# Graph and expert kernel: split inputs copied into PSUM, two linear banks, one-hots built chunk by chunk from an SBUF pattern

## Chip, cores and metric

The kernel runs on one core of one Trainium2 chip. The metric is device time in microseconds, the median of three runs.

## Reference

Two relational graph layers (2,500 nodes, 256 features, 8 edge types, 42,500 edges sorted by destination) are followed by a mixture of two experts.

```python
def _rgcn_layer(x, W, self_w, b, src, dst, edge_type, num_nodes):
    xW = jnp.einsum('ni,rio->rno', x, W)
    msg = xW[edge_type, src]
    agg = jax.ops.segment_sum(msg, dst, num_segments=num_nodes)
    return agg + x @ self_w + b
...
h = relu(_rgcn_layer(layernorm(x), W1, self_w1, b1, ...))
x = x + _rgcn_layer(h, W2, self_w2, b2, ...)
z = layernorm(x)
# router: softmax of mean(z) @ Wr + br, scaled by capacity, the two best of 8 experts, weights w_e
y = sum over the two experts of w_e * (gelu(z @ W1[e] + b1[e]) @ W2[e] + b2[e])
out = layernorm(y + z) * gamma + beta + x
```

## The kernel before

The edges are cut into 333 chunks of 128. For each chunk and layer GpSimd issues one indirect DMA that gathers 128 source rows (an f16 high part and an f16 low part, 512 values) into a ring of 16 slots. TensorE multiplies them by a one-hot of 96 columns (12 destinations times 8 types), which VectorE makes four chunks at a time, and VectorE adds the product from PSUM into an SBUF accumulator. When the 128 nodes of a tile are complete, ScalarE writes the high f16 part and VectorE the low part ("split"), ScalarE clears the slot, and TensorE does the 56 matmuls of the linear part, spread over nine chunks. Layer 2 starts when all 20 tiles of layer 1 are stored; the experts start when all of layer 2 is done. Each engine runs its program in order, and a gather waits only for the matmuls of the chunk 16 before it.

Of the kernel before, what the change touches and what calls it, by code (L numbers as in the profile page):

```python
# [46 lines left out]
SR = 4  # L47
# [10 lines left out]
LIN_PIECES = 9  # L58
LIN_N = 2 + 3 * KT + 3 * NB
XG = [(0, 4), (4, 8), (8, 12), (12, 16), (16, 20)]  # L60
LB = [(0, 8), (8, 16), (16, 20)]
CONV = 3
WC = NW // CONV
# [19 lines left out]
FIRST = [min(c for c in range(NCH) if high(c) + WIN - 1 >= P * t) for t in range(NT)]  # L83
LINAT = []
for _t in range(NT):
    LINAT.append(max(READY[_t] + 4, LINAT[-1] + LIN_PIECES + 1 if LINAT else 0))
SPLITAT = [s - 2 for s in LINAT]
SELFAT = [s - 3 for s in LINAT]
ENDAT = [s + LIN_PIECES for s in LINAT]
XFAT = [s + 23 for s in LINAT]  # L90
STEPS = XFAT[-1] + 1
# [6 lines left out]
def fast_self_use(L, t):  # L98
    return t if L == 0 else NT + max(2 * t - 1, 0)


def fast_xf_use(t):
    return NT + min(2 * t + 2, 2 * NT - 1)
# [6 lines left out]
def general_xf_use(t):  # L110
    return NT + 2 * t + 1


def program(nc, x, src, dst, etype, gW, gS, gB, Wr, br, W1, b1, W2, b2, gamma, beta, out):
# [5 lines left out]
    with ctx:  # L120
# [19 lines left out]
        hf = sb("hf", [P, 2, D])  # L140
        ident = sb("ident", [P, P])
        ident16 = sb("ident16", [P, P], F16)
        pattern = sb("pattern", [P, SC])
# [22 lines left out]
        plin = ctx.enter_context(nc.psum_tensor("plin", [P, 512], F32))  # L166
        ptr = ctx.enter_context(nc.psum_tensor("ptr", [P, 512], F32))
        pbase = ctx.enter_context(nc.psum_tensor("pbase", [P, 512], F32))
        pmisc = ctx.enter_context(nc.psum_tensor("pmisc", [P, 512], F32))
# [35 lines left out]
        cleared = sem("cleared")  # L205
        split_hi = sem("split_hi")
# [9 lines left out]
        tail = sem("tail")  # L216
        xh_hi = sem("xh_hi")
# [4 lines left out]
        gen_key = sem("gen_key")  # L222
        gen_now = sem("gen_now")
# [60 lines left out]
        ln_cols = hf[:, :, :].rearrange("p b d -> p (b d)")  # L284
# [167 lines left out]
        def _(eng):  # L452
# [65 lines left out]
            for t in range(NT):  # L518
                m = rows_of(t)
                eng.wait_ge(tail, TAIL_N * (t + 1))  # L520
                eng.tensor_tensor(xs[0:m, t, :], xs[0:m, t, :], bet[0:m, :], ALU.add).then_inc(beta_added, 1)

            for q in range(FGROUPS):
                n = FG if q < FGROUPS - 1 else N - FG * q
                for k in range(2 * FT):
                    eng.wait_ge(high_ready, 2 * FT * q + k + 1)
                    eng.tensor_tensor(hid[:, q % 2, k, 1, 0:n], g32[k % HR][:, 0:n], hid[:, q % 2, k, 0, 0:n],  # L527
                                      ALU.subtract).then_inc(low_ready, 1)

        @block.scalar  # L530
        def _(eng):
# [19 lines left out]

            def convert_high(L, i):
                eng.wait_ge(w_in[L], 32)
                eng.activation(W16[L][:, WC * i:WC * (i + 1), 0, :], Wraw[:, WC * i:WC * (i + 1), :], ACT.Copy,
                               scale=WSCALE).then_inc(w_hi, 1)
# [9 lines left out]
            def split_high(L, t, h):  # L565
                T, m = L * NT + t, rows_of(t)
                if T >= 2:
                    eng.wait_ge(lin_done, T - 1)
                eng.activation(stage[:, T % 2, 0, h * R:(h + 1) * R, 0:m], agg_tile(t, h, m),  # L569
                               ACT.Copy).then_inc(split_hi, 1)  # L570

            def clear(L, t):
                T = L * NT + t
                eng.wait_ge(split_lo, KT * (T + 1))
# [5 lines left out]
            def relu_rows(t):  # L580
                m = rows_of(t)
                eng.wait_ge(lin_done, t + 1)
                if t >= 2:
                    eng.wait_ge(h_lo, t - 1)
                eng.activation(hf[0:m, t % 2, :], plin[0:m, 0:D], ACT.Relu, scale=1.0 / WSCALE).then_inc(h_f, 1)  # L585
                eng.wait_ge(h_f, t + 1)
                eng.activation(h_rows[0:m, t, 0:D], hf[0:m, t % 2, :], ACT.Copy).then_inc(h_hi, 1)

            def xf_high(t):
                m = rows_of(t)  # L590
                eng.wait_ge(tail, TAIL_N * (t + 1))
                if t >= 2:
                    eng.wait_ge(xfT_ready, t - 1)
                eng.activation(xh[0:m, t % 2, 0:D], xfr[0:m, t, :], ACT.Copy).then_inc(xh_hi, 1)
# [13 lines left out]
            with eng.If(bad == 0):  # L608
                for L in range(2):
                    for c in range(STEPS):  # L610
                        if L == 0 and c in (8, 10, 12):
                            convert_high(0, (c - 8) // 2)
                        if L == 0 and c in (60, 64, 68):
                            if c == 60:
                                eng.wait_ge(chunk_add, c)
                            convert_high(1, (c - 60) // 4)
# [10 lines left out]
                        if c in LINAT:  # L627
                            t = at(LINAT, c)
# [9 lines left out]
            with eng.Else():  # L638
                for L in range(2):
                    for i in range(CONV):  # L640
                        convert_high(L, i)
                for T in range(2 * NT):
                    L, t = T // NT, T % NT
                    eng.wait_ge(gen_mm, (T + 1) * NCH)
                    for h in range(KT):
                        for b in range(2):
                            s = P * (t % RT) + b * (P // 2)
                            ins = eng.activation(agg[:, h, :, s:s + P // 2], pchunk[2 * h + b][:, :].rearrange(
# [28 lines left out]
            for q in range(FGROUPS):  # L677
                n = FG if q < FGROUPS - 1 else N - FG * q
                for k in range(2 * FT):
# [5 lines left out]
                    eng.activation(g32[k % HR][:, 0:n], pchunk[k % SR][:, 0:n], ACT.Gelu, bias=b1T[:, k:k + 1],  # L685
# [5 lines left out]
        def _(eng):  # L691
# [8 lines left out]
            for j in range(ROWS):  # L700
                ins = eng.transpose(plin[0:1, j * P:(j + 1) * P], emin[:, j:j + 1], ident[:, :])
# [6 lines left out]
            def turn_self(L, t, use):  # L708
                m = rows_of(t)
                rows = ln_rows if L == 0 else h_rows  # L710
                if use > 0:
                    eng.wait_ge(selfT_ready, selfs_until(L, t))
                    if L == 1:
                        eng.wait_ge(xfT_ready, xfs_until(use))
# [7 lines left out]
            def selfs_until(L, t):  # L722
                return L * NT + t

            def xfs_until(use):
                return xf_before[use]

            def products(L, t, k0, k1):
                T, m = L * NT + t, rows_of(t)
                b = T % 2  # L730
                acc = plin[0:m, 0:D]
                for k in range(k0, k1):
                    if k < 2:
                        if k == 0:
                            if L == 0:
                                if t == 0:
                                    eng.wait_ge(gb_lo, 1)
                                else:
                                    eng.wait_ge(h_f, t)
                            elif t == 0:  # L740
                                eng.wait_ge(h_f, NT)
                            else:
                                eng.wait_ge(tail, TAIL_N * (t - 1) + 1)
                            if t == 0:
                                eng.wait_ge(w_lo, CONV * (L + 1))
                        eng.matmul(acc, ones16[0:1, 0:m], gb16[0:1, L, k, :], start=(k == 0), stop=False)  # L746
# [5 lines left out]
                    else:  # L752
                        i = k - 2 - 3 * KT
                        (h, r), (sx, sw) = (i // 3 // R, i // 3 % R), PAIRS[i % 3]
                        if r == 0 and i % 3 == 0:
                            eng.wait_ge(split_lo, KT * T + h + 1)
# [5 lines left out]
            def turn_xf(t, selfs):  # L762
                m = rows_of(t)
                eng.wait_ge(xh_lo, t + 1)
                eng.wait_ge(selfT_ready, selfs)
                if t > 0:
                    eng.wait_ge(xfT_ready, t)
# [7 lines left out]
            with eng.If(bad == 0):  # L775
                xf_before = {fast_self_use(1, t): max(t - 1, 0) for t in range(NT)}
                for L in range(2):
                    for c in range(STEPS):
# [14 lines left out]
                        if c in SELFAT:  # L793
                            t = at(SELFAT, c)
                            turn_self(L, t, fast_self_use(L, t))
# [4 lines left out]
                        if L == 1 and c in XFAT:  # L800
                            t = at(XFAT, c)
                            turn_xf(t, NT + min(t + 2, NT))
            with eng.Else():
                xf_before = {general_self_use(1, t): t for t in range(NT)}
                eng.matmul(pbase[:, 0:NCH], ones[0:1, :], base_f[0:1, 0:NCH], start=True, stop=True).then_inc(gen_base, 1)

                def chunk(first, last):
                    for h in range(KT):
                        for b in range(2):
                            for part in range(2):  # L810
                                ins = eng.matmul(pchunk[2 * h + b][:, :],
# [4 lines left out]
                for T in range(2 * NT):  # L816
# [22 lines left out]
            for k in range(KT):  # L839
                ins = eng.matmul(pmisc[0:1, 0:NE], sumc[:, k:k + 1], WrT[:, k, :], start=(k == 0), stop=(k == KT - 1))  # L840
            ins.then_inc(route_pe, 1)
            eng.wait_ge(route, ROUTE_WEIGHTS)
            eng.matmul(pmisc[:, 0:2], ones[0:1, :], lg[:, 2:4], start=True, stop=True).then_inc(route_pe, 1)

            ybank = [plin, ptr, pbase, pmisc]

            def up(q):
                n = FG if q < FGROUPS - 1 else N - FG * q
                for k in range(2 * FT):
# [3 lines left out]
                    if 2 * FT * q + k >= SR:  # L853
                        eng.wait_ge(gelu_done, 2 * FT * q + k - SR + 1)
                    i = 0
                    for sw, sx in PAIRS:
                        for h in range(KT):
                            ins = eng.matmul(pchunk[k % SR][:, 0:n], w1s[:, e, sw, h, f * P:(f + 1) * P],  # L858
# [30 lines left out]
        def _(eng):  # L889
# [26 lines left out]
            step(eng.tensor_copy(pattern[:, :], pattern_i[:, :]))  # L916
# [25 lines left out]
            eng.memset(ln_mv[:, NT - 1, :], 1.0).then_inc(ln_stats_in, 1)  # L942
# [39 lines left out]
            eng.tensor_copy(base_f, plin[0:1, 0:ROWS * P])  # L982
            step(eng.tensor_copy(base_row[:, :], plin[0:1, 0:ROWS * P]))
# [9 lines left out]

            def convert_low(L, i):
                eng.wait_ge(w_hi, CONV * L + i + 1)
                eng.scalar_tensor_tensor(out=W16[L][:, WC * i:WC * (i + 1), 1, :], in0=Wraw[:, WC * i:WC * (i + 1), :],
                                         scalar=WSCALE, in1=W16[L][:, WC * i:WC * (i + 1), 0, :], op0=ALU.mult,
                                         op1=ALU.subtract).then_inc(w_lo, 1)

            def split_low(L, t, h):  # L1000
                T, m = L * NT + t, rows_of(t)
                eng.wait_ge(split_hi, KT * T + h + 1)
                eng.tensor_tensor(stage[:, T % 2, 1, h * R:(h + 1) * R, 0:m], agg_tile(t, h, m),  # L1003
                                  stage[:, T % 2, 0, h * R:(h + 1) * R, 0:m], ALU.subtract).then_inc(split_lo, 1)

            def h_low(t):
                m = rows_of(t)
                eng.wait_ge(h_hi, t + 1)
                eng.tensor_tensor(h_rows[0:m, t, D:2 * D], hf[0:m, t % 2, :], h_rows[0:m, t, 0:D],
                                  ALU.subtract).then_inc(h_lo, 1)  # L1010

            def tile_tail(t, part):
# [3 lines left out]
                if part == 0:  # L1016
# [3 lines left out]
                    eng.scalar_tensor_tensor(out=xs[0:m, t, :], in0=plin[0:m, 0:D], scalar=1.0 / WSCALE,  # L1020
# [11 lines left out]
            def xf_low(t):  # L1032
                m = rows_of(t)
# [235 lines left out]
```

## Times and profile before

| | before |
|---|---|
| median of three runs | 1110.31 us (1108.41 to 1110.42) |
| profiled execution, its own time | 1105.19 us |
| span of the profile | 1103.4 us |
| busy PE / DVE / ACT / POOL | 704.3 / 607.7 / 296.3 / 763.4 us |
| chain that ended last, by engine | POOL 37%, PE 27%, DMA 17%, issue 13%, DVE 4% |
| mean granted TensorE clock | 0.774 |

PE is TensorE, DVE VectorE, ACT ScalarE, POOL GpSimd. Busy time is an instruction's own time, and the chain is followed back from the last instruction to what released each step. "issue" is time in which an engine waited for nothing that the profile shows. The span runs from the first to the last instruction.

### The profile page before, as it was taken

Reading aid. Unit: us, or ns where it says so; the run is one execution under the profiler, and the core shown is the slowest. Engines: PE = TensorE matmul, PEld = TensorE weight load, DVE = VectorE, ACT = ScalarE, POOL = GpSimd, SP = SyncE. Lnnn points to the kernel's source line nnn. Section 1 sums busy time; section 2 is a strip of 40 time slices with the busy share of each in tenths; the row PEclk is TensorE's granted clock in tenths of the full one; section 3 lists DMA queues with packets and bytes.
Section 4 is the critical chain, followed back from the end, with each engine's and each line's share of the span. In section 5 each row is a group of like instructions: output and inputs, shape, how many; then the busy total and the mean of one; then the engine's idle time right before and its main releaser. Section 6 shows DMA issues by size and latency. Waiting matters only on the chain.

```text
span 1103.4 us, 17073 instructions
## 1 busy us (share of the span) xinstructions
PE 704.3 (64%) x5881; PEld 491.8 (45%) x5881; DVE 607.7 (55%) x1580; ACT 296.3 (27%) x509; POOL 763.4 (69%) x769
## 2 busy tenths in 40 slices
PE   0137665676667666774476667656766677649996
PEld 0125444454445544453254445544544445425665
DVE  6645454544454444431455664656555655539786
ACT  5302321322122122221112232223222321236550
POOL 4577777777777777743777777777777777817450
PEclk9998777678666776676577666876787668769998
DMA  4653333333333333321333333333333333120001
GB/s 127 213 179 101 102 100 110 106 107 105 111 107 103 106 107 112 98 77 46 100 101 101 101 101 103 100 105 98 99 105 101 101 101 99 47 88 2 20 20 56
DMA packets 51561, 106.63 MB, mean 97 GB/s; under 512 B 11981, under 2 KB 30156, under 8 KB 51468
## 3 DMA queue, kind: packets, MB, share of 16 engines
q0 software_dynamic: 31968, 87.34, 27.5%
q1 hardware_dynamic: 17972, 16.60, 4.7%
q10 hardware_dynamic: 1528, 1.51, 0.4%
q8 instruction: 51, 0.84, 0.3%
q14 instruction: 42, 0.34, 0.1%
HBM read 97.72 MB, written 7.68 MB: 96 GB/s over the span
## 4 chain that ended last, share of the span: by engine, by line
POOL 37%; PE 27%; DMA 17%; issue 13%; DVE 4%; ACT 1%; SPq 1%; DVEq 0%; POOLq 0%; ACTq 0%
POOL ring L492 37%; PE plin L757 10%; DMA ring<-h,idx 8%; DMA ring<-lnx,idx 7%; PE pchunk L789 5%; PE pchunk L858 4%; PE plin L751 3%; PE pmisc L875 1%; PE plin L875 1%; PE pbase L875 1%; PE ptr L875 1%; PE plin L746 1%; DMA xs<-in_x 1%; DMA ring<-in_L_ffn_b 1%; DVE hf L921 0%
## 5 line engine op out<-in xcount | busy, mean ns | idle before, releaser
L789 PE MATMUL pchunk<-onehot,ring 128*128 128x96 f16 x2664 | 283.1, 244 | 328.4 <-DMA ring<-lnx,idx 170.2
L1071 DVE TENSOR_TENSOR agg<-agg,pchunk 128x192 f32 x666 | 235.8, 354 | 403.5 <-PE pchunk L789 384.8
L492 POOL DMA_INDIRECT ring<-h,idx x333 | 335.0, 1006 | 127.2 <-issue 85.6
L492 POOL DMA_INDIRECT ring<-lnx,idx x333 | 342.3, 1028 | 109.2 <-issue 85.7
L789 PEld LDWEIGHTS pchunk<-onehot,ring 128*128 128x128 f16 x2664 | 186.0, 116 | 444.8 <-DMA ring<-lnx,idx 221.3
L757 PE MATMUL plin<-W,stage 128*128 128x256 f16 (+1 forms) x1920 | 303.1, 304 | 0.0
L757 PEld LDWEIGHTS plin<-W,stage 128*128 128x128 f16 (+1 forms) x1920 | 198.0, 111 | 33.2
L562 ACT ACTIVATE selfT<-ptr 128x512 f16<-128x512 f32 (+1 forms) x40 | 23.5, 587 | 346.5 <-PE ptr L718 346.5
L1003 DVE TENSOR_TENSOR stage<-agg,stage 128x1024 f16<-128x1024 f32 (+1 forms) x80 | 96.8, 1212 | 24.3 <-ACT stage L569 24.1
L1047 DVE TENSOR_TENSOR onehot<-pattern,keyT 128x384 f16<-128x384 f32 x168 | 92.1, 550 | 0.4 <-issue 0.4
L576 ACT ACTIVATE agg<-small 128x2048 f32<-128x2048 f32 x36 | 69.0, 1918 | 75.9 <-DVE stage L1003 75.9
L527 POOL TENSOR_TENSOR agg<-ring,agg 128x512 f16<-128x512 f32 (+1 forms) x40 | 51.5, 1308 | 49.3 <-ACT agg L688 47.8
L569 ACT ACTIVATE stage<-agg 128x1024 f16<-128x1024 f32 (+1 forms) x80 | 78.2, 1029 | 0.0
L751 PE MATMUL plin<-W,selfT 128*128 128x256 f16 (+1 forms) x240 | 65.4, 412 | 0.0
L858 PE MATMUL pchunk<-turned,W 128*128 128x512 f16 (+1 forms) x240 | 52.9, 380 | 5.4 <-DVE W L1175 3.9
L602 ACT ACTIVATE turned<-ptr 128x128 f16<-128x128 f32 (+1 forms) x80 | 20.8, 274 | 116.1 <-PE ptr L771 116.1
L585 ACT ACTIVATE hf<-plin 128x256 f32<-128x256 f32 (+1 forms) x20 | 7.6, 382 | 157.4 <-PE plin L757 157.4
L858 PEld LDWEIGHTS pchunk<-turned,W 128*128 128x128 f16 x240 | 23.5, 99 | 32.4 <-issue 5.0
L685 ACT ACTIVATE ring<-pchunk,small 128x512 f32<-128x512 f32 (+1 forms) x40 | 27.0, 675 | 34.0 <-PE pchunk L858 32.8
L751 PEld LDWEIGHTS plin<-W,selfT 128*128 128x128 f16 (+1 forms) x240 | 26.3, 134 | 21.0 <-issue 16.1
L746 PE MATMUL plin<-gb,ones 1*128 1x256 f16 (+1 forms) x80 | 23.9, 400 | 5.5 <-ACT hf L585 3.2
L688 ACT ACTIVATE agg<-ring 128x512 f16<-128x512 f32 (+1 forms) x40 | 24.8, 620 | 1.3
(154 smaller groups left out, 500.8 us busy)
## 6 DMA issues: line engine op xcount, KB each, us to landing
ring<-lnx,idx POOLq DMA_INDIRECT x333, 2.8
ring<-h,idx POOLq DMA_INDIRECT x333, 2.8
turned<-in_L_gnn_W SPq DMA_DIRECT2D x2, 2048.0 KB, 10.0
h<-h_rows SPq DMA_DIRECT2D x19, 128.0 KB
out_rows<-ring SPq DMA_DIRECT2D x19, 128.0 KB, 1.8
lnx<-ln_rows SPq DMA_DIRECT2D x2, 1024.0 KB
xs<-in_x ACTq DMA_DIRECT2D x2, 512.0 KB, 4.9
xs<-in_x SPq DMA_DIRECT2D x2, 512.0 KB, 8.9
```

Of the source, the lines that this page charges most:

```text
L492: eng.indirect_dma_start(out=gath[g % GR], out_offset=None, in_=table[L][:, :], in_offset=bass.IndirectOffsetOnAxis(ap=idx[:, c:c + 1], ax ...
L527: eng.tensor_tensor(hid[:, q % 2, k, 1, 0:n], g32[k % HR][:, 0:n], hid[:, q % 2, k, 0, 0:n], ALU.subtract).then_inc(low_ready, 1)
L569: eng.activation(stage[:, T % 2, 0, h * R:(h + 1) * R, 0:m], agg_tile(t, h, m), ACT.Copy).then_inc(split_hi, 1)
L576: eng.activation(agg[:, :, :, s:s + P].rearrange("p h r n -> p (h r) n"), zero.rearrange("p (a b) -> p a b", a=1).to_broadcast([P, KT * R, ...
L751: eng.matmul(acc, selfT[:, b, 2 * h + sx, 0:m], W16[L][:, KT * R + h, sw, :], start=False, stop=False)
L757: ins = eng.matmul(acc, stage[:, b, sx, h * R + r, 0:m], W16[L][:, KT * r + h, sw, :], start=False, stop=(k == LIN_N - 1))
L789: ins = eng.matmul(pchunk[g % SR][:, h * SC:(h + 1) * SC], gath[s][:, part * D + h * P:part * D + (h + 1) * P], hot, start=(part == 0), st ...
L858: ins = eng.matmul(pchunk[k % SR][:, 0:n], w1s[:, e, sw, h, f * P:(f + 1) * P], xfT[:, h, sx, FG * q:FG * q + n], start=(i == 0), stop=(i ...
L875: ins = eng.matmul(ybank[i][0:mt, 0:D], hid[:, q % 2, k, sh, i * P:i * P + mt], w2s[:, k // FT, sw, k % FT, :], start=(k == 0 and sh == 0 ...
L1003: eng.tensor_tensor(stage[:, T % 2, 1, h * R:(h + 1) * R, 0:m], agg_tile(t, h, m), stage[:, T % 2, 0, h * R:(h + 1) * R, 0:m], ALU.subtrac ...
L1047: eng.tensor_tensor(onehot[:, b % NOB, 0:n, :], pattern[:, :].rearrange("p (a s) -> p a s", a=1).to_broadcast([P, n, SC]), keyT[:, OB * q: ...
L1071: eng.tensor_tensor(to, to, pchunk[g % SR][:, 0:KT * SC].rearrange("p (h r n) -> p h r n", h=KT, r=R), ALU.add).then_inc(chunk_add, 1)
```

## The change

- The low parts of the splits (aggregate, weights, rows of layer 1, rows for the experts) subtract from a copy in PSUM, no longer from SBUF. ScalarE makes that copy. For the aggregate and the weights it goes through one bank, `phi`, 512 values at a time, handed back and forth between ScalarE and VectorE.
- The linear part alternates between two PSUM banks, and the ring of banks for the chunk products has three in place of four.
- The one-hots of four chunks are four instructions, each comparing the pattern with one column of keys as a scalar operand.
- The clear of a tile comes three steps after its split, the weights are converted in nine pieces per layer in place of three, and the additions of beta go between the groups of the expert stage on GpSimd.

```diff
-SR = 4
+SR = 3
-CONV = 3
-WC = NW // CONV
+WC = 2
+CONV = NW // WC
...
+CLEARAT = [s + 3 for s in SPLITAT[:-3]] + [NCH + STEP for STEP in (60, 61, 62)]
...
 def split_high(L, t, h):        # scalar
     eng.activation(stage[:, T % 2, 0, h * R:(h + 1) * R, 0:m], agg_tile(t, h, m),
                    ACT.Copy).then_inc(split_hi, 1)
+    if t < LAST:
+        for j in range(2):
+            take_phi(split_lo, 2 * (KT * T + h) + j + 1)
+            eng.activation(phi[:, :].rearrange("p (r n) -> p r n", r=R // 2),
+                           agg_tile(t, h, m)[:, R // 2 * j:R // 2 * (j + 1), :], ACT.Copy).then_inc(phi_full, 1)
...
 def split_low(L, t, h):         # vector
     eng.wait_ge(split_hi, KT * T + h + 1)
-    eng.tensor_tensor(stage[:, T % 2, 1, h * R:(h + 1) * R, 0:m], agg_tile(t, h, m),
-                      stage[:, T % 2, 0, h * R:(h + 1) * R, 0:m], ALU.subtract).then_inc(split_lo, 1)
...
+    for j in range(2):
+        r0, r1 = h * R + R // 2 * j, h * R + R // 2 * (j + 1)
+        phi_taken()
+        eng.tensor_tensor(stage[:, T % 2, 1, r0:r1, :], phi[:, :].rearrange("p (r n) -> p r n", r=R // 2),
+                          stage[:, T % 2, 0, r0:r1, :], ALU.subtract).then_inc(split_lo, 1)
...
 def one_hots(L, q):             # vector
-    eng.tensor_tensor(onehot[:, b % NOB, 0:n, :],
-                      pattern[:, :].rearrange("p (a s) -> p a s", a=1).to_broadcast([P, n, SC]),
-                      keyT[:, OB * q:OB * q + n].rearrange("p (a s) -> p a s", s=1).to_broadcast([P, n, SC]),
-                      ALU.is_equal).then_inc(onehot_ready, 1)
+    for j in range(n):
+        ins = eng.tensor_scalar(onehot[:, b % NOB, j, :], pattern, keyT[:, OB * q + j:OB * q + j + 1], None,
+                                ALU.is_equal)
+    ins.then_inc(onehot_ready, 1)
...
 def products(L, t, k0, k1):     # tensor
-    acc = plin[0:m, 0:D]
+    acc = plin[b][0:m, 0:D]
...
-                                    eng.wait_ge(h_f, t)
...
+                            if 2 <= T < NT + 2:
+                                eng.wait_ge(h_lo, T - 1)
```

## Rows read from the trace of the kernel before

**Rows 1.** The page's costliest groups: the gathers of each layer on GpSimd.

```profile
L492 POOL DMA_INDIRECT ring<-h,idx x333 | 335.0, 1006 | 127.2 <-issue 85.6
L492 POOL DMA_INDIRECT ring<-lnx,idx x333 | 342.3, 1028 | 109.2 <-issue 85.7
```

**Rows 2.** Timeline, layer 2, GpSimd and VectorE: start, duration (us), instruction, idle before.

```profile
704.06 1.22 DVE L1003 TENSOR_TENSOR stage<-agg,stage 128x1024 f16<-128x1024 f32 x1
704.15 1.96 POOL L492 DMA_INDIRECT ring<-h,idx  x1 [0.30 <-PE pchunk L789]
...
711.25 0.35 DVE L1071 TENSOR_TENSOR agg<-agg,pchunk 128x192 f32 x1 [0.52 <-PE pchunk L789]
711.44 0.95 POOL L492 DMA_INDIRECT ring<-h,idx  x1 [0.30 <-PE pchunk L789]
...
713.76 0.55 DVE L1047 TENSOR_TENSOR onehot<-pattern,keyT 128x384 f16<-128x384 f32 x1
713.95 1.19 POOL L492 DMA_INDIRECT ring<-h,idx  x1 [0.30 <-issue]
```

More of the change, by code:

```diff
@@ L58 @@
 LIN_PIECES = 9
+LAST = NT - 1
 LIN_N = 2 + 3 * KT + 3 * NB
@@ L61 @@
 LB = [(0, 8), (8, 16), (16, 20)]
-CONV = 3
-WC = NW // CONV
+WC = 2
+CONV = NW // WC
+PH = P * R // 2
 GSEM = 6
@@ L83 @@
 FIRST = [min(c for c in range(NCH) if high(c) + WIN - 1 >= P * t) for t in range(NT)]
+SELFAT = [s - 1 for s in READY]
+SPLITAT = [s + 2 for s in READY[:-1]] + [NCH]
 LINAT = []
 for _t in range(NT):
-    LINAT.append(max(READY[_t] + 4, LINAT[-1] + LIN_PIECES + 1 if LINAT else 0))
-SPLITAT = [s - 2 for s in LINAT]
-SELFAT = [s - 3 for s in LINAT]
+    LINAT.append(max(SPLITAT[_t] + 2, LINAT[-1] + LIN_PIECES + 1 if LINAT else 0))
+CLEARAT = [s + 3 for s in SPLITAT[:-3]] + [NCH + STEP for STEP in (60, 61, 62)]
 ENDAT = [s + LIN_PIECES for s in LINAT]
 XFAT = [s + 23 for s in LINAT]
-STEPS = XFAT[-1] + 1
+STEPS = max(XFAT[-1], CLEARAT[-1]) + 1
+CONV1 = [8 + i for i in range(CONV)]
+CONV2 = [SPLITAT[3 + i // 3] + 6 + 3 * (i % 3) for i in range(CONV)]
+PTR_SELF = [(SELFAT[_t], "self", _t) for _t in range(NT)]
+PTR_BOTH = sorted(PTR_SELF + [(XFAT[_t], "xf", _t) for _t in range(NT)])
 def at(table, c):
@@ L98, in fast_self_use, with fast_earlier @@
 def fast_self_use(L, t):
-    return t if L == 0 else NT + max(2 * t - 1, 0)
+    return t if L == 0 else NT + PTR_BOTH.index((SELFAT[t], "self", t))
 def fast_xf_use(t):
-    return NT + min(2 * t + 2, 2 * NT - 1)
+    return NT + PTR_BOTH.index((XFAT[t], "xf", t))
+def fast_earlier(use):
+    earlier = [kind for _, kind, _ in PTR_BOTH[:max(use - NT, 0)]]
+    return min(use, NT) + earlier.count("self"), earlier.count("xf")
 def general_self_use(L, t):
@@ L111, in general_xf_use, with general_earlier @@
     return NT + 2 * t + 1
+def general_earlier(use):
+    both = max(use - NT, 0)
+    return min(use, NT) + (both + 1) // 2, both // 2
 def program(nc, x, src, dst, etype, gW, gS, gB, Wr, br, W1, b1, W2, b2, gamma, beta, out):
@@ L165, in program @@
         pchunk = [ctx.enter_context(nc.psum_tensor(f"pchunk{i}", [P, 512], F32)) for i in range(SR)]
-        plin = ctx.enter_context(nc.psum_tensor("plin", [P, 512], F32))
+        plin = [ctx.enter_context(nc.psum_tensor(f"plin{i}", [P, 512], F32)) for i in range(2)]
         ptr = ctx.enter_context(nc.psum_tensor("ptr", [P, 512], F32))
-        pbase = ctx.enter_context(nc.psum_tensor("pbase", [P, 512], F32))
-        pmisc = ctx.enter_context(nc.psum_tensor("pmisc", [P, 512], F32))
+        ppat = ctx.enter_context(nc.psum_tensor("ppat", [P, 512], F32))
+        phi = ctx.enter_context(nc.psum_tensor("phi", [P, 512], F32))
+        pattern = sb("pattern", [P, SC])[:, :]
+        pbase = phi
+        banks4 = [*pchunk, ppat]
+        ybank = [*plin, ptr, phi]
         edges_in = [sem(f"edges_in{a}") for a in range(3)]
@@ L205, in program @@
         cleared = sem("cleared")
+        phi_full = sem("phi_full")
         split_hi = sem("split_hi")
@@ L216, in program @@
         tail = sem("tail")
+        xf_copy = sem("xf_copy")
         xh_hi = sem("xh_hi")
@@ L222, in program @@
         gen_key = sem("gen_key")
+        gen_pbase = sem("gen_pbase")
         gen_now = sem("gen_now")
@@ L517, in _ @@
             eng.wait_ge(ends_in, 32)
[L518 to L521, printed above, removed]
+            eng.wait_ge(tail, TAIL_N * NT)
             for q in range(FGROUPS):
@@ L528, in _ @@
                                       ALU.subtract).then_inc(low_ready, 1)
+                for t in range(4 * q, 4 * q + 4):
+                    m = rows_of(t)
+                    eng.tensor_tensor(xs[0:m, t, :], xs[0:m, t, :], bet[0:m, :], ALU.add).then_inc(beta_added, 1)
         @block.scalar
@@ L550, in _, with take_phi @@
             eng.activation(gb16[0:1, :, 0, :], gb[0:1, :, :], ACT.Copy, scale=WSCALE).then_inc(gb_hi, 1)
+            phi_last = [w_lo, 0]
+            def take_phi(reader, value):
+                if phi_last[1] > 0:
+                    eng.wait_ge(phi_last[0], phi_last[1])
+                phi_last[:] = [reader, value]
             def convert_high(L, i):
+                k0, k1 = WC * i, WC * (i + 1)
                 eng.wait_ge(w_in[L], 32)
-                eng.activation(W16[L][:, WC * i:WC * (i + 1), 0, :], Wraw[:, WC * i:WC * (i + 1), :], ACT.Copy,
-                               scale=WSCALE).then_inc(w_hi, 1)
+                eng.activation(W16[L][:, k0:k1, 0, :], Wraw[:, k0:k1, :], ACT.Copy, scale=WSCALE).then_inc(w_hi, 1)
+                take_phi(w_lo, CONV * L + i + 1)
+                eng.activation(phi[:, :].rearrange("p (k d) -> p k d", d=D), Wraw[:, k0:k1, :], ACT.Copy,
+                               scale=WSCALE).then_inc(phi_full, 1)
             def keep_self(L, t, use):
@@ L570, in split_high @@
                                ACT.Copy).then_inc(split_hi, 1)
+                if t < LAST:
[3 more added lines that the diff above has]
+                                       agg_tile(t, h, m)[:, R // 2 * j:R // 2 * (j + 1), :], ACT.Copy).then_inc(phi_full, 1)
             def clear(L, t):
                 T = L * NT + t
-                eng.wait_ge(split_lo, KT * (T + 1))
+                eng.wait_ge(split_hi, KT * (T + 1))
+                eng.wait_ge(split_lo, 2 * KT * (T + 1))
                 s = P * (t % RT)
@@ L581, in relu_rows @@
                 m = rows_of(t)
+                acc = plin[t % 2]
                 eng.wait_ge(lin_done, t + 1)
-                if t >= 2:
-                    eng.wait_ge(h_lo, t - 1)
-                eng.activation(hf[0:m, t % 2, :], plin[0:m, 0:D], ACT.Relu, scale=1.0 / WSCALE).then_inc(h_f, 1)
+                eng.activation(acc[0:m, D:2 * D], acc[0:m, 0:D], ACT.Relu, scale=1.0 / WSCALE).then_inc(h_f, 1)
                 eng.wait_ge(h_f, t + 1)
-                eng.activation(h_rows[0:m, t, 0:D], hf[0:m, t % 2, :], ACT.Copy).then_inc(h_hi, 1)
+                eng.activation(h_rows[0:m, t, 0:D], acc[0:m, D:2 * D], ACT.Copy).then_inc(h_hi, 1)
             def xf_high(t):
@@ L593, in xf_high @@
                     eng.wait_ge(xfT_ready, t - 1)
+                if t < NT - 2:
+                    eng.activation(plin[t % 2][0:m, D:2 * D], xfr[0:m, t, :], ACT.Copy).then_inc(xf_copy, 1)
                 eng.activation(xh[0:m, t % 2, 0:D], xfr[0:m, t, :], ACT.Copy).then_inc(xh_hi, 1)
@@ L610, in _ @@
                     for c in range(STEPS):
[L611 to L616, printed above, removed]
+                        if L == 0 and c in CONV1:
+                            convert_high(0, at(CONV1, c))
+                        if L == 0 and c in CONV2:
+                            convert_high(1, at(CONV2, c))
                         if c in SELFAT:
@@ L626, in _ @@
                                 split_high(L, t, h)
-                        if c in LINAT:
-                            t = at(LINAT, c)
+                        if c in CLEARAT:
+                            t = at(CLEARAT, c)
                             if L * NT + t + RT < 2 * NT:
@@ L638, in _ @@
             with eng.Else():
+                phi_last[:] = [w_lo, 0]
+                eng.wait_ge(gen_pbase, 1)
                 for L in range(2):
@@ L700, in _ @@
             for j in range(ROWS):
[L701 removed]
+                ins = eng.transpose(plin[0][0:1, j * P:(j + 1) * P], emin[:, j:j + 1], ident[:, :])
             ins.then_inc(rows_turned, 1)
@@ L706, in _, with ptr_read, turn_self @@
             bad = eng.value_load(order_bad, min_val=0, max_val=1)
-            def turn_self(L, t, use):
+            def ptr_read(selfs, xfs):
+                if selfs > 0:
+                    eng.wait_ge(selfT_ready, selfs)
+                if xfs > 0:
+                    eng.wait_ge(xfT_ready, xfs)
+            def turn_self(L, t, earlier):
                 m = rows_of(t)
                 rows = ln_rows if L == 0 else h_rows
[L711 to L714, printed above, removed]
+                ptr_read(*earlier)
                 for h in range(KT):
@@ L734, in products @@
                         if k == 0:
[L735 to L738, printed above, removed]
-                                    eng.wait_ge(h_f, t)
[L740 to L743, printed above, removed]
+                            if T == 0:
+                                eng.wait_ge(gb_lo, 1)
                             if t == 0:
                                 eng.wait_ge(w_lo, CONV * (L + 1))
+                            if 2 <= T < NT + 2:
+                                eng.wait_ge(h_lo, T - 1)
+                            elif T >= NT + 2:
+                                eng.wait_ge(tail, TAIL_N * (t - 2) + 1)
+                                eng.wait_ge(xh_lo, t - 1)
                         eng.matmul(acc, ones16[0:1, 0:m], gb16[0:1, L, k, :], start=(k == 0), stop=False)
@@ L755, in products @@
                         if r == 0 and i % 3 == 0:
-                            eng.wait_ge(split_lo, KT * T + h + 1)
+                            eng.wait_ge(split_hi, KT * T + h + 1)
+                            eng.wait_ge(split_lo, 2 * (KT * T + h + 1))
                         ins = eng.matmul(acc, stage[:, b, sx, h * R + r, 0:m], W16[L][:, KT * r + h, sw, :],
@@ L760, in products, with turn_xf @@
                             ins.then_inc(lin_done, 1)
-            def turn_xf(t, selfs):
+            def turn_xf(t, earlier):
                 m = rows_of(t)
                 eng.wait_ge(xh_lo, t + 1)
-                eng.wait_ge(selfT_ready, selfs)
-                if t > 0:
-                    eng.wait_ge(xfT_ready, t)
+                ptr_read(*earlier)
                 for h in range(KT):
@@ L775, in _ @@
             with eng.If(bad == 0):
-                xf_before = {fast_self_use(1, t): max(t - 1, 0) for t in range(NT)}
                 for L in range(2):
@@ L794, in _ @@
                             t = at(SELFAT, c)
-                            turn_self(L, t, fast_self_use(L, t))
+                            turn_self(L, t, fast_earlier(fast_self_use(L, t)))
                         for t in range(NT):
@@ L801, in _ @@
                             t = at(XFAT, c)
-                            turn_xf(t, NT + min(t + 2, NT))
+                            turn_xf(t, fast_earlier(fast_xf_use(t)))
             with eng.Else():
-                xf_before = {general_self_use(1, t): t for t in range(NT)}
                 eng.matmul(pbase[:, 0:NCH], ones[0:1, :], base_f[0:1, 0:NCH], start=True, stop=True).then_inc(gen_base, 1)
@@ L831, in _ @@
                     chunk(False, True)
-                    turn_self(L, t, general_self_use(L, t))
+                    turn_self(L, t, general_earlier(general_self_use(L, t)))
                     products(L, t, 0, LIN_N)
                     if L == 1:
-                        turn_xf(t, T + 1)
+                        turn_xf(t, general_earlier(general_xf_use(t)))
             eng.wait_ge(ffn_const_in, 32)
@@ L852, in up @@
                         eng.wait_ge(w1_ready[k // 2], 2)
-                    if 2 * FT * q + k >= SR:
-                        eng.wait_ge(gelu_done, 2 * FT * q + k - SR + 1)
+                    if 2 * FT * q + k >= 4:
+                        eng.wait_ge(gelu_done, 2 * FT * q + k - 3)
                     i = 0
@@ L915, in _ @@
             eng.tensor_scalar(ehigh, chunk_i, SLOPE, DEV, ALU.mult, ALU.add)
-            step(eng.tensor_copy(pattern[:, :], pattern_i[:, :]))
+            step(eng.tensor_copy(pattern, pattern_i[:, :]))
             eng.wait_ge(consts_v, 4)
@@ L981, in _ @@
             eng.wait_ge(rows_turned, len(blocks) + 2)
-            eng.tensor_copy(base_f, plin[0:1, 0:ROWS * P])
-            step(eng.tensor_copy(base_row[:, :], plin[0:1, 0:ROWS * P]))
+            eng.tensor_copy(base_f, plin[0][0:1, 0:ROWS * P])
+            step(eng.tensor_copy(base_row[:, :], plin[0][0:1, 0:ROWS * P]))
             step(eng.tensor_scalar(base_row[:, :], base_row[:, :], RN - 1, None, ALU.bitwise_and))
@@ L992, in _, with phi_taken @@
             bad = eng.value_load(order_bad, min_val=0, max_val=1)
+            uses = [0]
+            def phi_taken():
+                uses[0] += 1
+                eng.wait_ge(phi_full, uses[0])
             def convert_low(L, i):
+                k0, k1 = WC * i, WC * (i + 1)
+                phi_taken()
                 eng.wait_ge(w_hi, CONV * L + i + 1)
-                eng.scalar_tensor_tensor(out=W16[L][:, WC * i:WC * (i + 1), 1, :], in0=Wraw[:, WC * i:WC * (i + 1), :],
-                                         scalar=WSCALE, in1=W16[L][:, WC * i:WC * (i + 1), 0, :], op0=ALU.mult,
-                                         op1=ALU.subtract).then_inc(w_lo, 1)
+                eng.tensor_tensor(W16[L][:, k0:k1, 1, :], phi[:, :].rearrange("p (k d) -> p k d", d=D),
+                                  W16[L][:, k0:k1, 0, :], ALU.subtract).then_inc(w_lo, 1)
             def split_low(L, t, h):
@@ L1002, in split_low @@
                 eng.wait_ge(split_hi, KT * T + h + 1)
-                eng.tensor_tensor(stage[:, T % 2, 1, h * R:(h + 1) * R, 0:m], agg_tile(t, h, m),
-                                  stage[:, T % 2, 0, h * R:(h + 1) * R, 0:m], ALU.subtract).then_inc(split_lo, 1)
+                if t == LAST:
+                    eng.tensor_tensor(stage[:, T % 2, 1, h * R:(h + 1) * R, 0:m], agg_tile(t, h, m),
+                                      stage[:, T % 2, 0, h * R:(h + 1) * R, 0:m], ALU.subtract).then_inc(split_lo, 2)
+                    return
+                for j in range(2):
+                    r0, r1 = h * R + R // 2 * j, h * R + R // 2 * (j + 1)
+                    phi_taken()
+                    eng.tensor_tensor(stage[:, T % 2, 1, r0:r1, :], phi[:, :].rearrange("p (r n) -> p r n", r=R // 2),
+                                      stage[:, T % 2, 0, r0:r1, :], ALU.subtract).then_inc(split_lo, 1)
             def h_low(t):
@@ L1033, in xf_low @@
                 m = rows_of(t)
+                if t < NT - 2:
+                    eng.wait_ge(xf_copy, t + 1)
                 eng.wait_ge(xh_hi, t + 1)
-                eng.tensor_tensor(xh[0:m, t % 2, D:2 * D], xfr[0:m, t, :], xh[0:m, t % 2, 0:D],
-                                  ALU.subtract).then_inc(xh_lo, 1)
+                full = plin[t % 2][0:m, D:2 * D] if t < NT - 2 else xfr[0:m, t, :]
+                eng.tensor_tensor(xh[0:m, t % 2, D:2 * D], full, xh[0:m, t % 2, 0:D], ALU.subtract).then_inc(xh_lo, 1)
             with eng.If(bad == 0):
@@ L1080, in _ @@
                                 eng.wait_ge(folded, n + 2)
-                        if L == 0 and c in (11, 13, 15):
-                            convert_low(0, (c - 11) // 2)
-                        if L == 0 and c in (62, 66, 70):
-                            convert_low(1, (c - 62) // 4)
+                        if L == 0 and c - 1 in CONV1:
+                            convert_low(0, at(CONV1, c - 1))
+                        if L == 0 and c - 1 in CONV2:
+                            convert_low(1, at(CONV2, c - 1))
                         for h in range(KT):
@@ L1104, in _ @@
                 eng.wait_ge(gen_key, 2)
+                uses[0] = 0
+                eng.sem_inc(gen_pbase, 1)
                 for L in range(2):
@@ L1169, in _ @@
             eng.wait_ge(route_pe, 2)
-            eng.tensor_scalar(wcol, pmisc[:, 0:2], WSCALE, None, ALU.mult).then_inc(wcol_ready, 1)
+            eng.tensor_scalar(wcol, phi[:, 0:2], WSCALE, None, ALU.mult).then_inc(wcol_ready, 1)
             for b in range(4):
@@ L1227, in finish @@
                 step(ins)
+                eng.wait_ge(beta_added, 4 * q + 4)
                 for i in range(4):
```

31 lines of the change are left out of this document (11 added, 20 removed).

## The prediction

> In both graph layers the kernel is bound by GpSimd's issue of gathers: 333 per layer, each 1028 or 1006 ns plus about 0.30 us between two of them, with hardly any wait that ends on another engine's work [rows 1]. An undisturbed gather takes 0.95 us; one that starts under a VectorE split of two SBUF operands takes 1.96 us and ends about when that split is over, and one that starts under a one-hot takes 1.19 us, while one that starts under the accumulation, which has a PSUM operand, keeps its 0.95 us [rows 2]. So an operation with two SBUF operands holds the gather up, and one with a PSUM operand does not.
>
> What can be won is the time above 0.95 us: 333 x 0.078 + 333 x 0.056 = 45 us [rows 1], all of it on the path that sets the end. By length and frequency I put some 26 us of it to splits and weight conversions and most of the rest to one-hots. The splits' part should vanish. ScalarE's extra copies and the handing over of one PSUM bank cost VectorE a few microseconds per tile, but the ring of 16 gathers, 20 us deep, hides that. The second linear bank and the later clear save about 3 us at the end of layer 1.
>
> The one-hots are the open term. The accumulation of 192 values takes 0.35 us and the one-hot of 384 takes 0.55 us [rows 2], about 150 ns plus 1.04 ns a value, so a chunk's 96 values take up to 0.25 us, four of them 1.0 us in place of 0.55 us. If an operation with one SBUF input does not hold the gather up, or only for its own 0.25 us, 0 to 12 us stay. Likeliest sum: 45 - 12 + 3 = 36 us less, of which I trust 32, so 1078 us.
>
> The strongest way to the other side is that these four hold the gather up as one block of 1.0 us: 0.8 gathers per block, 0.5 us each, 67 us over 167 blocks against 20 us now, which eats the 25 us of the splits and gives 1130 us.
>
> I predict 1078 us, 1060 to 1100 us, with chances of 0.86 for faster, 0.04 for the same, 0.10 for slower.

## The result and the profile after

The changed kernel took 1055.62 us (median of four runs, 1054.37 to 1057.12) against 1109.36 us before (1105.65 to 1110.42): a ratio of 0.952, 95% interval 0.9495 to 0.9548. The profiled span fell from 1103.4 to 1053.9 us, 49.5 us; the profiled execution of before was one of its quickest, so the medians lie a little further apart, 53.7 us.

From the page of the changed kernel, the engines' busy times and the costliest groups (line, engine, operation, count | busy us, mean ns | idle before):

```profile
PE 688.2 (65%) x5881; PEld 490.6 (47%) x5881; DVE 665.6 (63%) x2166; ACT 400.4 (38%) x709; POOL 720.5 (68%) x769
...
L514 POOL DMA_INDIRECT ring<-h,idx x333 | 317.6, 954 | 122.0 <-issue 89.9
L1115 DVE TENSOR_TENSOR agg<-agg,pchunk 128x192 f32 x666 | 234.7, 352 | 261.5 <-PE pchunk L820 226.0
L514 POOL DMA_INDIRECT ring<-lnx,idx x333 | 317.8, 954 | 109.4 <-issue 83.8
...
L1045 DVE TENSOR_TENSOR stage<-phi,stage 128x512 f16<-128x512 f32 x152 | 104.7, 689 | 60.5 <-ACT phi L605 59.3
L1092 DVE TENSOR_SCALAR onehot<-pattern,keyT 128x96 f16<-128x96 f32 x666 | 142.3, 287 | 0.4 <-issue 0.4
L605 ACT ACTIVATE phi<-agg 128x512 f32<-128x512 f32 x152 | 90.0, 592 | 99.1 <-DVE stage L1045 99.1
```

These L514 rows answer to [rows 1]. The mean gather fell from 1028 and 1006 ns to 954 ns in both layers, and the gathers' busy time from 677.3 to 635.4 us, by 41.9 us; the idle time between them, without the gap between the two layers, is 202.4 us in both traces. VectorE got 58 us more work and ScalarE 104 us more, and neither shows in the end: both have room, and the gathers run 16 chunks ahead.

The timeline of the changed kernel in layer 1 (start, duration in us, engine, instruction) answers to [rows 2]:

```profile
289.60 0.68 DVE L1045 TENSOR_TENSOR stage<-phi,stage 128x512 f16<-128x512 f32 x1
289.67 0.95 POOL L514 DMA_INDIRECT ring<-lnx,idx  x1 [0.31 <-issue]
...
302.10 0.80 DVE L1092 TENSOR_SCALAR onehot<-pattern,keyT 128x96 f16<-128x96 f32 x4
302.25 0.95 POOL L514 DMA_INDIRECT ring<-lnx,idx  x1 [0.30 <-issue]
```

These two keep their 0.95 us. In the whole trace 57 gathers start under a split that reads PSUM, and none of them is held; 96 start under a one-hot, and 14 of them are held, by 0.02 to 0.08 us each and by 0.6 us in all (the very first gather is left out: it is some 0.25 us longer in every trace). In the trace of before some holds were larger than [rows 2] showed. The weight conversions of 1.75 us cost most each:

```profile
61.04 1.75 DVE L996 SCALAR_TENSOR_TENSOR W<-turned,W 128x1536 f16<-128x1536 f32 x1
61.11 2.50 POOL L492 DMA_INDIRECT ring<-lnx,idx  x1 [0.30 <-issue]
```

Each gather's time above 0.95 us in the trace of before, put down to the VectorE instruction whose end it waited for, adds up to 24.1 us for splits, 11.4 us for one-hots, 5.9 us for conversions and 1.5 us for the rest. To hold a gather, the VectorE instruction must have begun a little earlier. Two gathers of layer 1 in the trace of before, which started 0.036 us and 0.040 us after a one-hot:

```profile
193.20 0.63 DVE L1047 TENSOR_TENSOR onehot<-pattern,keyT 128x384 f16<-128x384 f32 x1
193.24 0.95 POOL L492 DMA_INDIRECT ring<-lnx,idx  x1 [0.30 <-issue]
...
460.60 0.55 DVE L1047 TENSOR_TENSOR onehot<-pattern,keyT 128x384 f16<-128x384 f32 x1
460.64 1.34 POOL L492 DMA_INDIRECT ring<-lnx,idx  x1 [0.30 <-issue]
```

The first went through and the one-hot took 0.63 us in place of 0.55 us; the second was held to 0.83 us after the one-hot's end.

The other 8 us lie at the ends of the layers. Before, timeline at the end of layer 1, the bias product of the last tile and the first gather of layer 2, and under them the granted clock (third figure from the end) in the last tile's products:

```profile
498.99 0.64 PE L746 MATMUL plin<-gb,ones 1*68 1x256 f16 x2 [3.22 <-ACT hf L585]
...
512.07 0.95 POOL L492 DMA_INDIRECT ring<-h,idx  x1 [26.01 <-DMA h<-h_rows]
```

```profile
499.00:508.20 9.20, 9.18 (x56) 7.69 (x56) 0.43 (x1) 0.38 (x1) 0.00 (x0) 0.69 0.04 14
```

The same three of the changed kernel:

```profile
472.36 0.40 PE L779 MATMUL plin<-gb,ones 1*68 1x256 f16 x2
...
482.62 0.95 POOL L514 DMA_INDIRECT ring<-h,idx  x1 [20.79 <-DMA h<-h_rows]
```

```profile
472.40:478.80 6.40, 6.38 (x57) 5.91 (x56) 0.42 (x1) 0.75 (x2) 0.00 (x0) 1.00 0.06 20
```

Before, TensorE stood idle for 3.22 us until the previous tile's ReLU, itself queued behind a clear on ScalarE, had emptied the only linear bank. With two banks it goes straight on, and its 56 matmuls then took 6.4 us, all at the upper clock level (2.4 GHz), where before they took 9.2 us at 0.69, a mix of both levels. The gap between the two layers' gathers shrank by 5.2 us, the stretch from the last gather of layer 2 to the router by 3.9 us (28.5 to 24.6 us); the experts took 1.1 us longer (126.7 to 127.8 us). At the end of layer 2, too, the last tile of before had waited for the only bank, this time for VectorE to empty it:

```profile
962.97 0.40 PE L746 MATMUL plin<-gb,ones 1*68 1x256 f16 x2 [2.32 <-DVE xs L1020]
```

### The profile page after: what moved, and what is told of

Read it like the earlier page. It is cut to its first block, busy times and chain, and to the rows that moved or that the text cites. A ratio compares the mean times of both kernels' runs of the same rounds, so it can differ in the third digit from the quotient of the medians.

```text
span 1053.9 us, 18093 instructions
## 1 busy us (share of the span) xinstructions
PE 688.2 (65%) x5881; PEld 490.6 (47%) x5881; DVE 665.6 (63%) x2166; ACT 400.4 (38%) x709; POOL 720.5 (68%) x769
## 4 chain that ended last, share of the span: by engine, by line
POOL 31%; PE 28%; DMA 20%; issue 12%; DVE 6%; ACT 1%; SPq 1%; DVEq 0%; POOLq 0%
POOL ring L514 31%; DMA ring<-lnx,idx 11%; PE plin L791 11%; DMA ring<-h,idx 8%; PE pchunk L820 5%; PE pchunk L886 3%; PE plin L784 3%; PE plin L903 2%; PE plin L779 1%; PE phi L903 1%; PE ptr L903 1%; PE ppat L886 1%; DMA xs<-in_x 1%; DMA ring<-in_L_ffn_b 1%; DVE ln_cols L949 1%
## 5 line engine op out<-in xcount | busy, mean ns | idle before, releaser
L514 POOL DMA_INDIRECT ring<-h,idx x333 | 317.6, 954 | 122.0 <-issue 89.9
L514 POOL DMA_INDIRECT ring<-lnx,idx x333 | 317.8, 954 | 109.4 <-issue 83.8
L1045 DVE TENSOR_TENSOR stage<-phi,stage 128x512 f16<-128x512 f32 x152 | 104.7, 689 | 60.5 <-ACT phi L605 59.3
L1092 DVE TENSOR_SCALAR onehot<-pattern,keyT 128x96 f16<-128x96 f32 x666 | 142.3, 287 | 0.4 <-issue 0.4
L605 ACT ACTIVATE phi<-agg 128x512 f32<-128x512 f32 x152 | 90.0, 592 | 99.1 <-DVE stage L1045 99.1
L621 ACT ACTIVATE plin<-plin 128x256 f32<-128x256 f32 (+1 forms) x20 | 7.3, 363 | 103.0 <-PE plin L791 103.0
L886 PE MATMUL pchunk<-turned,W 128*128 128x512 f16 (+1 forms) x180 | 41.2, 383 | 5.2 <-DVE W L1221 3.9
L723 ACT ACTIVATE ring<-pchunk,small 128x512 f32<-128x512 f32 (+1 forms) x30 | 20.3, 676 | 33.6 <-PE pchunk L886 31.0
L886 PEld LDWEIGHTS pchunk<-turned,W 128*128 128x128 f16 x180 | 17.6, 99 | 25.6 <-issue 5.4
L903 PE MATMUL plin<-W,agg 128*128 128x256 f16 x240 | 27.0, 273 | 0.0
```

The lines of the kernel that those rows point to most:

```text
L514: eng.indirect_dma_start(out=gath[g % GR], out_offset=None, in_=table[L][:, :], in_offset=bass.IndirectOffsetOnAxis(ap=idx[:, c:c + 1], ax ...
L605: eng.activation(phi[:, :].rearrange("p (r n) -> p r n", r=R // 2), agg_tile(t, h, m)[:, R // 2 * j:R // 2 * (j + 1), :], ACT.Copy).then_i ...
L886: ins = eng.matmul(banks4[k % 4][:, 0:n], w1s[:, e, sw, h, f * P:(f + 1) * P], xfT[:, h, sx, FG * q:FG * q + n], start=(i == 0), stop=(i = ...
L903: ins = eng.matmul(ybank[i][0:mt, 0:D], hid[:, q % 2, k, sh, i * P:i * P + mt], w2s[:, k // FT, sw, k % FT, :], start=(k == 0 and sh == 0 ...
L1045: eng.tensor_tensor(stage[:, T % 2, 1, r0:r1, :], phi[:, :].rearrange("p (r n) -> p r n", r=R // 2), stage[:, T % 2, 0, r0:r1, :], ALU.sub ...
L1092: ins = eng.tensor_scalar(onehot[:, b % NOB, j, :], pattern, keyT[:, OB * q + j:OB * q + j + 1], None, ALU.is_equal)
```

## The experiments

**Theories.** A: a VectorE instruction with two SBUF tensors holds the gathers up, and taking those away is the gain. Rivals: B, the gain comes from the new order of the work (two banks, short pieces, later clears); C, not the operands but the length of one instruction makes the hold. The changed kernel is the yardstick of the first five runs: 1055.62 us, 635.4 us of gathers.

**1. Splits read SBUF again, all waits and copies kept.**

```diff
-eng.tensor_tensor(stage[:, T % 2, 1, r0:r1, :], phi[:, :].rearrange("p (r n) -> p r n", r=R // 2),
+eng.tensor_tensor(stage[:, T % 2, 1, r0:r1, :], agg_tile(t, h, m)[:, R // 2 * j:R // 2 * (j + 1), :],
```

> The changed kernel, with every wait and every copy into PSUM kept, but the 152 low-part subtractions of the aggregate read the accumulator in SBUF in place of its copy in PSUM (the same values). Theory A, an operation with two SBUF operands holds up a gather until it ends: before the change the splits held the gathers up for 24 us in all, in 76 pieces of 1.22 us; in 152 pieces of 0.69 us they should cost 15 to 30 us again, so 1070 to 1085 us, and the mean gather rises from 954 ns to about 980 ns. Rival B, the gain of the splits came from the new order of the work (short pieces, two linear banks, later clears): the time stays at 1055 to 1057 us and the mean gather at 954 ns.

Measured: 1074.86 us (1072.76 to 1077.03), a ratio to before of 0.9698 (0.9671 to 0.9724). Its gathers, and one of them in the timeline:

```profile
L514 POOL DMA_INDIRECT ring<-h,idx x333 | 327.5, 983 | 122.3 <-issue 89.6 <-DMA h<-h_rows 21.1 <-PE pchunk L820 11.6
L514 POOL DMA_INDIRECT ring<-lnx,idx x333 | 324.6, 975 | 109.4 <-issue 84.4 <-PE pchunk L820 16.8 <-DMA lnx<-ln_rows 8.2
```

```profile
227.00 0.68 DVE L1045 TENSOR_TENSOR stage<-agg,stage 128x512 f16<-128x512 f32 x1
227.14 1.37 POOL L514 DMA_INDIRECT ring<-lnx,idx  x1 [0.30 <-issue]
```

Only the place of one operand differs, and 19 us come back, with 16.7 us more of gather time (652.1 us). B falls for the splits.

**2. One-hots of before, one instruction for four chunks, pattern and keys as two SBUF tensors.**

```diff
-for j in range(n):
-    ins = eng.tensor_scalar(onehot[:, b % NOB, j, :], pattern, keyT[:, OB * q + j:OB * q + j + 1], None, ALU.is_equal)
+ins = eng.tensor_tensor(onehot[:, b % NOB, 0:n, :], <pattern, repeated n times>, <n keys, each broadcast over SC>, ALU.is_equal)
```

> The changed kernel with the one-hots of before: one instruction for four chunks, pattern and keys both read from SBUF as tensors. Theory A: the one-hots hold up gathers again, for which the trace of before shows 11 us in all, so 1064 to 1070 us, and a mean gather of about 970 ns. Rival B, the one-hots were never on the path that sets the end: 1054 to 1057 us, as VectorE has even less to do (0.55 us in place of 0.80 us for four chunks).

Measured: 1071.58 us (1070.50 to 1074.34), ratio 0.9668 (0.9639 to 0.9697).

```profile
L514 POOL DMA_INDIRECT ring<-lnx,idx x333 | 328.0, 985 | 109.3 <-issue 96.5 <-PE pchunk L820 12.8
L514 POOL DMA_INDIRECT ring<-h,idx x333 | 324.5, 974 | 120.6 <-issue 88.3 <-DMA h<-h_rows 19.4 <-PE pchunk L820 12.8
```

```profile
308.49 0.55 DVE L1091 TENSOR_TENSOR onehot<-pattern,keyT 128x384 f16<-128x384 f32 x1
308.71 1.16 POOL L514 DMA_INDIRECT ring<-lnx,idx  x1 [0.31 <-issue]
```

16 us come back, and the gathers cost 17.1 us more (652.5 us): a little over the range of A, far from B. Of the 17.1 us some 15 us are holds; the rest is that an undisturbed gather took 0.956 us in this trace, in place of 0.953 us. The one-hots are worth as much as the splits, although VectorE is less busy with them in this form.

**3. One-hots chunk by chunk, but as comparisons of two SBUF tensors.**

```diff
-    ins = eng.tensor_scalar(onehot[:, b % NOB, j, :], pattern, keyT[:, OB * q + j:OB * q + j + 1], None, ALU.is_equal)
+    ins = eng.tensor_tensor(onehot[:, b % NOB, j:j + 1, :], <pattern>, <key of chunk j, broadcast over SC>, ALU.is_equal)
```

> The changed kernel with one-hots still made chunk by chunk, four instructions of 96 values, but each a comparison of two SBUF tensors (the key as a broadcast tensor) in place of a tensor and a scalar column. Theory A, it is the second SBUF tensor that holds the gather up: each of the four holds it again, 5 to 15 us more if a gather gets in between two of them (1060 to 1071 us), up to 40 us more if it doesn't. Rival C, it is the length of one instruction, and short ones let the gather through: under 2 us more, 1054 to 1058 us.

Measured: 1059.10 us (1056.91 to 1060.45), ratio 0.9544 (0.9517 to 0.9572), an interval that overlaps the changed kernel's.

```profile
L514 POOL DMA_INDIRECT ring<-lnx,idx x333 | 320.4, 962 | 109.3 <-issue 92.0 <-PE pchunk L820 17.4
L514 POOL DMA_INDIRECT ring<-h,idx x333 | 319.4, 959 | 121.5 <-issue 89.5 <-DMA h<-h_rows 20.4 <-PE pchunk L820 11.6
...
L1092 DVE TENSOR_TENSOR onehot<-pattern,keyT 128x96 f16<-128x96 f32 x666 | 127.0, 252 | 0.4 <-issue 0.4
```

The gathers cost 4.4 us more (639.8 us) where one instruction of 384 cost 17.1 us more. The time lies below the range of A and just over that of C: cut into four, the same comparison of the same tensors hardly holds. Only some 2 us of the 4.4 us are holds, as an undisturbed gather again took 0.956 us. Cutting alone takes away most of the one-hots' part.

**4. One instruction of 384 values with one scalar key for four chunks.** Three of four chunks are summed with another chunk's key.

```diff
-    ins = eng.tensor_scalar(onehot[:, b % NOB, j, :], pattern, keyT[:, OB * q + j:OB * q + j + 1], None, ALU.is_equal)
+ins = eng.tensor_scalar(onehot[:, b % NOB, 0:n, :], <pattern, repeated n times>, keyT[:, OB * q:OB * q + 1], None, ALU.is_equal)
```

> The changed kernel with one instruction of 384 values for the one-hots of four chunks, the pattern repeated and the first chunk's key as the scalar for all four (so three of four chunks are summed with another chunk's key). One SBUF tensor, and as long as the instruction of before that held gathers up for 16 us in this schedule. Theory A, the second SBUF tensor makes the hold: mean gather 954 ns, 1054 to 1058 us. Rival C, length alone makes it, as four short comparisons of two tensors cost only 3.5 us: 1068 to 1074 us and a mean gather near 980 ns.

Measured: 1061.49 us (1061.29 to 1061.88), ratio 0.9564 (0.9541 to 0.9588).

```profile
L514 POOL DMA_INDIRECT ring<-lnx,idx x333 | 320.6, 963 | 109.3 <-issue 85.6 <-PE pchunk L820 15.5 <-DMA lnx<-ln_rows 8.2
L514 POOL DMA_INDIRECT ring<-h,idx x333 | 319.9, 961 | 120.7 <-issue 90.2 <-DMA h<-h_rows 19.5 <-PE pchunk L820 11.0
...
L1091 DVE TENSOR_SCALAR onehot<-pattern,keyT 128x384 f16<-128x384 f32 x166 | 72.2, 437 | 0.4 <-issue 0.4
```

```profile
55.72 0.41 DVE L1091 TENSOR_SCALAR onehot<-pattern,keyT 128x384 f16<-128x384 f32 x1
55.82 1.14 POOL L514 DMA_INDIRECT ring<-lnx,idx  x1 [0.30 <-issue]
```

Neither expectation holds. An instruction with a single SBUF tensor does hold the gather, again until its own end, which goes against A as stated. The sum is 5.1 us of gather time (640.5 us), not C's 13 us or more: it ran in 0.41 us where the two-tensor one took 0.55 us, so there was less to wait for. So the scalar key alone, without cutting, also takes away most of the one-hots' part. C falls in its plain form: PSUM splits of 0.69 us hold nothing, and nor does every instruction that reads one SBUF tensor: in the eight traces 14 gathers met a statistics instruction (bn_stats, 0.43 us) in its middle, and none was held.

**5. Splits and one-hots of runs 1 and 2 together.** The diff is that of both.

> The changed kernel with the low-part subtractions reading the accumulator in SBUF and the one-hots of before, all else as changed. Theory A: the two parts add up, 26 to 41 us more, so 1082 to 1097 us; what then still lies between it and the kernel before, some 12 to 28 us, is the weight conversions (6 us of hold-ups in the trace of before), and the shorter ends of the two layers (8 to 9 us by the two traces). Rival B, the new order of the work carries the gain: within 5 us of 1056 us.

Measured: 1091.90 us (1090.19 to 1095.15), ratio 0.9853 (0.9821 to 0.9885).

```profile
L514 POOL DMA_INDIRECT ring<-lnx,idx x333 | 338.0, 1015 | 109.3 <-issue 88.3 <-PE pchunk L820 12.8 <-DMA lnx<-ln_rows 8.2
L514 POOL DMA_INDIRECT ring<-h,idx x333 | 334.9, 1006 | 120.6 <-issue 90.2 <-DMA h<-h_rows 19.4 <-PE pchunk L820 11.0
```

The parts add up: 19.2 + 16.0 = 35.2 us apart, 36.3 us together, with 37.5 us more of gather time (672.9 us). What is left to the kernel before, 1108.05 - 1091.90 = 16.2 us, is near the sum of the conversions and the rest (5.9 + 1.5 us) and the layer ends (8.0 us net), 15.4 us; no run put these back one by one.

**6. The kernel before with the one-hots alone changed.**

```diff
-eng.tensor_tensor(onehot[:, b % NOB, 0:n, :], <pattern, repeated n times>, <n keys, each broadcast over SC>, ALU.is_equal)
+for j in range(n):
+    ins = eng.tensor_scalar(onehot[:, b % NOB, j, :], pattern[:, :], keyT[:, OB * q + j:OB * q + j + 1], None, ALU.is_equal)
```

> The kernel before with the one-hots alone changed, four instructions with the key as a scalar, everything else as before. Theory A: the 11 us of hold-ups put down to one-hots in the trace of before go, those of the splits and conversions (30 us) stay, so 1094 to 1101 us and mean gathers of 985 to 1010 ns. Rival B, the new order of the rest is needed for any gain, or the longer one-hots (0.80 us in place of 0.55 us for four chunks) cost VectorE what they save: 1104 to 1112 us.

Measured: 1097.95 us (1095.64 to 1101.67) against 1110.71 us, ratio 0.9891 (0.9855 to 0.9927).

```profile
L492 POOL DMA_INDIRECT ring<-lnx,idx x333 | 339.7, 1020 | 109.1 <-issue 93.9 <-PE pchunk L789 15.2
L492 POOL DMA_INDIRECT ring<-h,idx x333 | 331.7, 996 | 127.6 <-issue 88.0 <-DMA h<-h_rows 26.5 <-PE pchunk L789 13.1
```

The gain comes without the rest of the change, 12.8 us by the medians, so B falls for the one-hots too. The profiles show less, as the profiled execution of before was one of its quickest: the span is 5.7 us shorter and the gather time 5.9 us (671.4 against 677.3 us). The holds of one-hots fell from 11.4 us to about 1 us, but with another pacing the gathers ran into the other instructions more (conversions 7.1 us against 5.9 us, splits 25.0 us against 24.1 us), and an undisturbed gather took 0.956 us, which is 2 us over 666. How much of a hold is met depends on where the gathers fall, so a part's price moves by a few microseconds from schedule to schedule.

## Why the prediction was wrong in size and right in direction

**The main cause.** GpSimd's issue of 666 gathers sets the pace of both graph layers, and VectorE instructions with two SBUF inputs held it up when they had begun first. The change takes the holds away: the mean gather fell from 1028 and 1006 ns to 954 ns, 41.9 of the 49.5 us by which the profiled span shrank. With the splits alone reading SBUF again, every wait kept, the kernel went from 1055.62 to 1074.86 us; with the old one-hots alone put back, to 1071.58 us; with both, to 1091.90 us. With the splits read from PSUM, 57 gathers started under one and none was held; read from SBUF, at the same length, 76 of 89 were.

**Right: the bound and the pool.** The prediction read off that the gathers bound the layers, that only their time above 0.95 us can be won, and that this is 45 us. 41.9 us of it went. It was also right that the copies into PSUM and the handing over of one bank do not show: ScalarE's 104 us and VectorE's 58 us of added busy time were hidden behind gathers that run 16 chunks ahead.

**Right in kind: splits and conversions.** Their holds were put at 26 us; the trace of before has 24.1 and 5.9 us. A gather that met a conversion of 1.75 us took 2.50 us. The Trainium skill, page "SBUF — State Buffer", section "SBUF: two separate sides", describes the lock between the two engines: a VectorE instruction with two SBUF inputs (against a GpSimd instruction that reads SBUF), or in a mode that takes both ports, keeps the shared pair to its end if it starts first. The trace agrees, down to the order: of two gathers that started 0.036 and 0.040 us behind a one-hot of 0.55 us, the first went through in 0.95 us and the second was held to 1.34 us.

**The step that failed: what the new one-hots leave.** For four short one-hots with a scalar key the prediction let "0 to 12 us stay", and its sum took the 12. That is more than all holds of one-hots in the trace of before, 11.4 us; in the trace of the changed kernel they came to 0.6 us. The price was built as if a gather lost up to a whole short instruction of 0.25 us, on the reading that a held gather "ends about when that split is over". It does not end there: it ends 0.83 us after the VectorE instruction (0.83 us behind splits of 1.22 and 0.68 us, conversions of 1.75 us and one-hots of 0.55 us), and an undisturbed one lasts 0.95 us. So a gather loses only what is left of the instruction 0.12 us after its own start, and it is held only if the instruction had begun a little before it: for one-hots of 384 values from 0.040 us on with two SBUF tensors, from 0.095 us on with a scalar key, and never up to 0.036 and 0.083 us. Of a one-hot of 0.26 us this leaves next to nothing; the longest such hold in the changed kernel was 0.08 us. Cutting the one-hots and giving them a scalar key each do most of it alone: four two-tensor comparisons of 96 values gave 1059.10 us, one of 384 values with a scalar key 1061.49 us, where one of 384 values with two tensors gave 1071.58 us and both edits together 1055.62 us.

**Wrong in its reason: one SBUF tensor is not harmless in itself.** The prediction left it open whether an operation with one SBUF input holds the gather up; the theory after the result said it doesn't. One comparison of 384 values with a scalar key held gathers until its end (0.41 us long, gather of 1.14 us) and the kernel took 1061.49 us. The Trainium skill, page "VectorE: DVE Perf Modes", section "The perf-mode tier table", gives this kind of instruction from fp32 SBUF a double-rate mode, which needs both read ports. The trace agrees in direction, with 0.41 us against 0.55 us for two tensors; no run shows the mode itself. An accumulation with a PSUM operand, or a statistics instruction of 0.43 us on one SBUF tensor, did not hold gathers.

**The rival that did not come.** Four one-hots in a row were priced as one block of 1.0 us, with 1130 us as the time. Four took 0.80 us, and of 96 gathers that started under one of them 82 kept their 0.95 us; a held one ends 0.83 us after one of the four, not after the row.

**Too small: the ends of the layers.** About 3 us were put to the end of layer 1 and none to that of layer 2. The traces show 5.2 and 3.9 us, less 1.1 us that the experts lost. At the end of layer 1 the 3.2 us wait for the single bank was only part of it: TensorE's last 56 matmuls of layer 1 also ran at the upper clock level (2.4 GHz), in 6.4 us, in place of 9.2 us at a mean granted clock of 0.69. At the end of layer 2 a wait of 2.3 us for the same bank went; how the rest of the 3.9 us arose was not followed up.

**The sum.** 45 - 12 + 3 was shaded from 36 to 32 us. With 42 us of holds gone and 8 us at the ends the same sum gives 50 us, the 49.5 us of the profiles; the medians lie 4 us further apart, as the profiled execution of before was one of its quickest. So the centre of 1078 us was 22 us too high: 9 us by the holds (33 us in the sum, 41.9 us measured), 5 us by the ends, 4 us by the shading and 4 us by the spread between profile and medians. The range's low end of 1060 us is what the sum gives with both terms right; it left nothing for that spread.

## What to carry to other kernels

Where GpSimd issues gathers back to back, look at its instruction's least duration, and put every longer one beside the VectorE instruction that runs at its start: the excess, summed, is what can be won. Put one input into PSUM, or cut long SBUF work into instructions of about 0.25 us, even if VectorE gets busier; count a hold as what remains of one instruction, not of a row of them. Which of two edits is worth more is seen only by undoing them one at a time.

## What the runs showed of the hardware that was not expected

- The hold works the other way too, but briefly. In the changed kernel four one-hots that started within 0.1 us of a gather took 0.97 and 1.06 us, in place of 0.80 us:

```profile
294.70 0.95 POOL L514 DMA_INDIRECT ring<-lnx,idx  x1 [0.31 <-issue]
294.71 0.97 DVE L1092 TENSOR_SCALAR onehot<-pattern,keyT 128x96 f16<-128x96 f32 x4
...
495.13 1.06 DVE L1092 TENSOR_SCALAR onehot<-pattern,keyT 128x96 f16<-128x96 f32 x4
495.21 0.95 POOL L514 DMA_INDIRECT ring<-h,idx  x1 [0.30 <-issue]
```

  They lose 0.17 and 0.26 us, not the gather's 0.95 us. The Trainium skill, page "SBUF — State Buffer", section "SBUF: two separate sides", has whoever starts first keep the shared ports for its whole instruction. For VectorE's instructions the runs agree, for the gather they do not: a one-hot of 0.55 us that lost to a gather took 0.63 us at most.
- One fp32 comparison with a scalar key ran 384 values in 0.41 us, but four of 96 took 0.80 us: the cut form costs twice the VectorE time, and yet the kernel with it took 5.9 us less by the medians (5.1 us less gather time).
